# A two-layer attention and expert kernel: loops written out, one gather, and two heads sharing a bank in the second layer

## The chip, the cores and the metric

The kernel runs on one core of a Trainium2 chip. The metric is the device time of one execution in microseconds (us); several executions are timed and their median is given. One further execution is recorded by the profiler.

## The reference

The input x is 2 batches of 1024 tokens of width 128. Two layers follow each other, each of the form x + attention(norm(x)) + ffn(norm(x)), with 16 heads of width 8.

```
layer 0 attention: scores = q k / sqrt(8); the 16 largest of each row keep their value, all others become 0;
                   softmax over the whole row (a zero counts as exp(0)); weighted sum of v; output projection
layer 0 ffn:       8 experts with 256 tokens each, given by an index table: gather tokens, W1, gelu, W2,
                   times a combine weight of (token, expert), added up at the token's place (first 1024 tokens)
layer 1 attention: plain softmax attention with the same shapes
layer 1 ffn:       one linear layer on x and W, both quantized in blocks of 32 to a 4-bit float grid
```

## The kernel before

Each engine has its own program, and semaphores tie them together; the order of work on an engine is written out by hand. Both layers go through normalization, projection (q and k are split into three bf16 parts, which are stored to the scratch tensors `q_d` and `k_d` and loaded again as rows for the matmuls), attention, and an output stage.

**Units and slots.** Attention works in 64 units a layer: one head, one batch, and one half (512) of its queries. `heads` (L297) runs eight units, each in a slot, per turn (or pass) `g`: two heads (`PAIR`), two batches, two halves, in the order that `place` (L285) gives. The first turn is written out, the seven others are a hardware loop (`Fori`, L301) on every engine, and three slots at the end finish what is under way. A unit passes through several slots: its scores and row maxima in the first, its shifted and exponentiated scores one and two slots later, its division three slots later.

**One unit.** `scores` (L1077): TensorE computes scores of 128 queries against 1024 keys, four times, into the two halves of `S`. VectorE finds the row maxima (L897; in layer 0 the 16 largest by L895, L907, L901). GpSimd turns them into subtrahends in bf16 parts (`subtrahends`), TensorE brings these into rows (L1108), ScalarE copies them behind the queries (L732). `shifted` (L1120): TensorE computes the scores again, transposed and with the subtrahend, for one block of 128 keys at a time into three banks `ring`; ScalarE exponentiates each from there into `E` (L726). Shift `kc` may start once the exponential that last used its bank is done; shift 3 therefore waits for exponential 0, shift 4 for exponential 1. In layer 0 there are masks in between (L1127, L1130, L719, L567). `weigh` (L1143): with 8 value columns and a column of ones as weights, four blocks of keys go to four groups of 32 rows of the bank `pv`, so that four partial sums lie in 4 x 9 rows. ScalarE copies `pv` to `ot` (L743), and `gather` (L1152), called the fold here, adds the four partial sums and turns them back with queries on partitions:

```python
m = pe.matmul(pv[:, t * VW:(t + 1) * VW], ot[:, t * P:(t + 1) * P], fold[:, :],
              start=True, stop=True)
```

ScalarE copies the result (L751), VectorE takes the reciprocal of the ninth column (L918), GpSimd multiplies (L592).

**Order on TensorE in a slot of layer 1** (`slot`, L1282 to L1297): shifts 3 and 4 of one unit, scores 0, shift 5, scores 1, shifts 6 and 7, first half of `weigh`, rows, scores 2, second half of `weigh`, shift 0 of the next unit, scores 3, shift 1, fold, shift 2. ScalarE's order (L815 to L825): exponentials 1 and 2, result copy, exponentials 3 to 7, row copy, copy to `ot`, exponential 0.

**Opening of layer 0.** SyncE issues all loads and stores. It stores the normalized tokens to `xn_d` (L403), then the parts of both batches (`store_parts`), then loads the heads (`load_heads`). GpSimd gathers by indirect DMA (`gather`, L455): weights of six blocks of 128 places, then tokens of sixteen blocks, then weights of ten; it waits for all, copies the weights out (L471), clears `ffn_out` (L472), and then makes the remainders of the values by subtractions (L477), between which ScalarE rounds the value parts (`value_part`, L698). TensorE transposes the gathered tokens (L1178) in slot 0 and ScalarE copies them (L710). The expert's first step stands in slot 0 on TensorE and ScalarE, and the scores of slot 1 stand behind ScalarE's part of it. Six such steps per turn (`expert`) go through layer 0.

**Opening of layer 1.** After `store_parts(1)` SyncE loads the units of four (head, batch) pairs, and then copies part of each to other partitions (`copy_up`, L358), on which the second of two score matmuls works. VectorE quantizes x in twelve steps in the first turn.

## Time and profile before

| | us |
|---|---|
| median of 3 executions (lowest to highest) | 1587.59 (1585.73 to 1590.05) |
| the profiled execution | 1587.38 |
| its span, first to last instruction | 1585.6 |
| TensorE matmuls busy | 1361.6 (86%) |
| VectorE busy | 1285.3 (81%) |
| ScalarE busy | 1084.6 (68%) |
| GpSimd busy | 831.2 (52%) |
| mean granted TensorE clock, share of full speed | 0.947 |

The profile names engines PE (matmuls), PEld (loads of weights into TensorE), DVE (VectorE), ACT (ScalarE), POOL (GpSimd) and SP (SyncE); a q behind a name is the part that issues. L with a number is the line of the kernel. Times are us from the start of the span, the second number of a row of a timeline is its duration, and in brackets stands how long the engine was idle before it and what released it; "issue" there means that nothing in the profile released it. The layer 0 attention runs from about 54 to 1047 us, layer 1 attention from 1121 to 1566.

### The profile page before, as it was taken

What the parts mean: (1) busy time and instruction counts of PE and PEld (TensorE: products, weight loads), DVE (VectorE), ACT (ScalarE), POOL (GpSimd) and SP (SyncE); (2) the same over time, 40 slices, a digit from 0 to 9 for tenths busy, and PEclk for the clock granted to TensorE, in tenths of its full rate; (3) what the DMA queues carried; (4) which work ended last, traced back from release to release, by engine and by line L of the source; (5) the groups of instructions that cost most, each with busy time, mean ns of one, the idle gap of its engine ahead of it and who ended that gap; (6) DMA issues with size and microseconds to landing.
All of it is one profiled execution on the core that took longest, in us unless ns stands there. A gap on an engine that the chain in (4) does not pass through costs nothing.

```text
span 1585.6 us, 34188 instructions
## 1 busy us (share of the span) xinstructions
PE 1361.6 (86%) x9254; PEld 573.3 (36%) x9254; DVE 1285.3 (81%) x1604; ACT 1084.6 (68%) x2188; POOL 831.2 (52%) x2231
## 2 busy tenths in 40 slices
PE   5179988898899898898898898974689999999997
PEld 2124334334344343333333333332133333333333
DVE  7399999799899899899899899815697777777772
ACT  4257776686686686677677687643367777777775
POOL 6657677577677678577668678630132211122220
PEclk9579999899999999999999999997699999999999
DMA  4300000000000000000000000002111111111100
GB/s 106 101 0 23 9 19 20 11 16 23 10 15 23 11 15 23 11 15 18 16 15 16 18 16 1 1 1 92 45 31 39 38 37 37 37 37 37 37 12 27
DMA packets 31880, 42.00 MB, mean 26 GB/s; under 512 B 5185, under 2 KB 15585, under 8 KB 31714
## 3 DMA queue, kind: packets, MB, share of 16 engines
q1 hardware_dynamic: 30690, 38.91, 8.1%
q0 software_dynamic: 1024, 1.12, 0.4%
q8 instruction: 75, 1.23, 0.3%
q14 instruction: 91, 0.75, 0.2%
HBM read 25.86 MB, written 7.86 MB: 21 GB/s over the span
## 4 chain that ended last, share of the span: by engine, by line
PE 62%; issue 13%; ACT 12%; POOL 7%; POOLq 3%; DVE 2%; DVEq 0%; ACTq 0%
PE ring L1120 14%; PE pv L1143 14%; PE pv L1152 6%; PE S L1089 5%; ACT E L726 5%; PE ring L1130 4%; PE ring L1127 4%; PE S L1095 3%; ACT u L719 3%; PE pv L1166 2%; POOL u L567 2%; PE S L1096 2%; PE ring L1214 2%; ACT ot L743 1%; PE ring L1108 1%
## 5 line engine op out<-in xcount | busy, mean ns | idle before, releaser
L726 ACT ACTIVATE E<-ring 128x512 f32<-128x512 f32 x1024 | 579.4, 611 | 209.4 <-PE ring L1130 179.6
L1120 PE MATMUL ring<-Qop,Kop 99*128 99x512 bf16 x1024 | 381.3, 393 | 58.8 <-ACT Qop L732 27.7
L897 DVE TENSOR_REDUCE rowmax<-S 128x1 f32<-128x1024 f32 x256 | 310.5, 1217 | 126.3 <-PE S L1091 126.3
L895 DVE MAX8 top<-S 128x8 f32<-128x1024 f32 x256 | 313.1, 1223 | 88.4 <-PE S L1096 88.3
L567 POOL TENSOR_SCALAR u<-u 128x512 bf16<-128x512 bf16 x512 | 305.1, 614 | 131.3 <-PE ring L1130 130.0
L719 ACT ACTIVATE u<-ring 128x512 bf16<-128x512 f32 x512 | 308.0, 603 | 37.3 <-PE ring L1120 37.1
L907 DVE MATCH_REPLACE8 R<-top,S 128x1024 f32<-128x1024 f32 x256 | 310.5, 1213 | 0.0
L901 DVE MAX8 top<-R 128x8 f32<-128x1024 f32 x256 | 309.1, 1208 | 0.0
L1143 PE MATMUL pv<-E,Vst 128*32 128x512 f32 x2048 | 277.9, 615 | 0.8 <-ACT E L726 0.7
L1120 PEld LDWEIGHTS ring<-Qop,Kop 99*128 99x128 bf16 x1024 | 100.0, 102 | 354.1 <-ACT E L726 188.9
L1127 PE MATMUL ring<-Qop,second 102*128 102x512 bf16 x512 | 201.3, 393 | 0.2
L1130 PE MATMUL ring<-u,neg_ident 128*128 128x512 bf16 x512 | 201.1, 393 | 0.0
L539 POOL TENSOR_SCALAR sub<-rowmax 128x4 f32<-128x4 f32 x64 | 20.1, 314 | 289.7 <-DVE rowmax L897 289.7
L1152 PE MATMUL pv<-fold,ot 128*128 128x9 f32 x1024 | 130.6, 255 | 24.3 <-ACT ot L743 24.3
L1152 PEld LDWEIGHTS pv<-fold,ot 128*128 128x128 f32 x1024 | 126.3, 193 | 56.5 <-ACT ot L743 53.1
L1095 PE MATMUL S<-Kop,Qop 72*128 72x512 bf16 x256 | 101.3, 396 | 51.7 <-ACT qr L767 17.9
L1089 PE MATMUL S<-Kop,Qop 64*128 64x512 bf16 x256 | 101.1, 396 | 22.9 <-DMA u<-Kop 19.7
L732 ACT CAST Qop<-ring 6x512 bf16<-6x512 f32 (+1 forms) x128 | 74.0, 578 | 63.6 <-PE ring L1108 62.4
L743 ACT COPY ot<-pv 128x512 f32<-128x512 f32 x128 | 76.2, 595 | 50.8 <-PE pv L1143 50.8
L1091 PE MATMUL S<-u 64*128 64x512 bf16 x256 | 101.2, 396 | 0.0
L1096 PE MATMUL S<-Kop,Qop 72*128 72x512 bf16 x256 | 100.3, 392 | 0.0
L1127 PEld LDWEIGHTS ring<-Qop,second 102*128 102x128 bf16 x512 | 56.2, 110 | 52.4 <-ACT u L719 6.9
(190 smaller groups left out, 1421.1 us busy)
## 6 DMA issues: line engine op xcount, KB each, us to landing
Qop<-q_d SPq DMA_DIRECT2D x64, 144.0 KB
Kop<-k_d SPq DMA_DIRECT2D x192, 48.0 KB
yT<-in_L_ffn_W_dram SPq DMA_DIRECT2D x16, 256.0 KB, 3.6
u<-Qop SPq DMA_DIRECT2D x32, 128.0 KB, 2.3
q_d<-parts_q SPq DMA_DIRECT2D x12, 256.0 KB, 3.3
k_d<-parts_k SPq DMA_DIRECT2D x4, 768.0 KB, 5.6
u<-Kop SPq DMA_DIRECT2D x32, 64.0 KB, 2.0
out_dram<-x_sb SPq DMA_DIRECT2D x4, 256.0 KB, 2.7
```

The costliest lines, as they stand in the source:

```text
L567: pool.tensor_scalar(u[:, par, kc, :], u[:, par, kc, :], 1.0, 0.0, ALU.min, ALU.max).then_inc(s_ones[l], 1)
L719: act.activation(u[:, par, kc, :], ring[kc % 3][:, :], ACT.Relu, scale=-STEEP).then_inc(s_mask[l], 1)
L726: act.activation(E[:, par, kc, :], ring[kc % 3][:, :], ACT.Exp).then_inc(s_E[l], 1)
L895: dve.max(top[:, par, t, 0:8], S[t % 2][:, :]).then_inc(s_m1[l], 1)
L897: dve.tensor_reduce(rowmax[:, par, t:t + 1], S[t % 2][:, :], AX_X, ALU.max).then_inc(s_m2[l], 1)
L901: dve.max(top[:, par, t, 8:16], R[:, t % 2, :]).then_inc(s_m2[l], 1)
L907: dve.match_replace(R[:, t % 2, :], top[:, par, t, 0:8], S[t % 2][:, :], LOW).then_inc(s_mr[l], 1)
L1120: pe.matmul(ring[kc % 3][:, :], Kop[k][b][0:KROWS, kc * P:(kc + 1) * P], Qop[k][b][0:KROWS, half * CH:(half + 1) * CH], start=True, stop=True,
L1127: pe.matmul(ring[kc % 3][:, :], second[0:XROWS, :], Qop[k][b][0:XROWS, half * CH:(half + 1) * CH], start=False, stop=False, skip_group_che ...
L1130: pe.matmul(ring[kc % 3][:, :], neg_ident[:, :], u[:, par, kc, :], start=False, stop=True, skip_group_check=True).then_inc(s_A[l], 1)
L1143: m = pe.matmul(pv[32 * j:32 * j + 32, :], Vst[b][:, kc, :], E[:, par, kc, :], start=(kc < 4), stop=(kc >= 4), skip_group_check=True)
L1152: m = pe.matmul(pv[:, t * VW:(t + 1) * VW], ot[:, t * P:(t + 1) * P], fold[:, :], start=True, stop=True)
```

## The change

Four things change.

1. `heads` writes out all eight turns, and `load_heads` likewise; every wait is then on a constant. The increment of a counter that waits on a register had on VectorE and GpSimd (L264) goes with it.
2. A scratch row holds 128 token values and 8 combine weights, put there by a store of its own; sixteen gathers bring both. The weights are copied out behind the subtractions of the value parts, and ScalarE's first exponential waits for that. ScalarE rounds the second value parts ahead of its copies of the gathered tokens.
3. The parts of one batch are stored (k first), awaited, and the units of both heads loaded, before the next batch. In layer 1 the order is by batch, half and head, so two units that follow each other are two heads on the same queries; loads wait per unit, and the copies to other partitions come behind both loads of a batch.
4. In layer 1 the two units of such a pair add up in one bank: the first head's values and ones stand in weight columns 0 to 8, the second's in columns 9 to 17 (`Vst_up`), so `weigh_pair` starts the accumulation with the first and ends it with the second. One copy to `ot`, one fold with 18 columns, one result copy, one reciprocal and one division follow per pair of slots.

```diff
--- before.py
+++ after.py
...
-        xn_d = dram("xn_d", [SRC, D], F32)
+        xn_d = dram("xn_d", [SRC, D + EXPERTS], F32)
...
+        Vst_up = [sb(f"Vst_up{b}", [P, KC, 32]) for b in range(BATCH)]
...
+        def place(s, lag, l=0):
 
             j = (s - lag) % TURN
+            if l == 1:
+                return j % 2, j // SLOTS, j % SLOTS // 2
             return j // SLOTS, j % SLOTS // 2, j % 2
...
         def heads(eng, slot):
 
-            for s in range(TURN):
-                slot(0, s, True, False)
-            with eng.Fori(1, HEADS // PAIR) as g:
+            for g in range(HEADS // PAIR):
                 for s in range(TURN):
-                    slot(g, s, False, False)
+                    slot(g, s, g == 0, False)
             for s in range(LAG_LAST):
                 slot(HEADS // PAIR, s, False, True)
...
-            def store_parts(l):
-
-                for b in range(BATCH):
-                    cols = slice(b * SEQ, (b + 1) * SEQ)
-
-                    sp.wait_ge(s_ph[l], 4 * (b + 1))
-                    sp.wait_ge(s_p2[l], 4 * (b + 1))
-                    for i in range(PARTS):
-                        sp.dma_start(q_d[l][:, i, :, cols], parts[0][:, i, cols]).then_inc(s_qkd[b][l], 16)
-                    sp.dma_start(k_d[l].rearrange("c p t -> p c t")[:, :, cols], parts[1][:, :, cols]) \
-                        .then_inc(s_qkd[b][l], 16)
+            def store_parts(l, b):
+
+                cols = slice(b * SEQ, (b + 1) * SEQ)
+
+                sp.wait_ge(s_ph[l], 4 * (b + 1))
+                sp.wait_ge(s_p2[l], 4 * (b + 1))
+                sp.dma_start(k_d[l].rearrange("c p t -> p c t")[:, :, cols], parts[1][:, :, cols]) \
+                    .then_inc(s_qkd[b][l], 16)
+                for i in range(PARTS):
+                    sp.dma_start(q_d[l][:, i, :, cols], parts[0][:, i, cols]).then_inc(s_qkd[b][l], 16)
...
             def load_heads(l):
-                for k in range(PAIR):
-                    for b in range(BATCH):
-                        if k == 0:
-                            sp.wait_ge(s_qkd[b][l], N_STORE)
+                for b in range(BATCH):
+                    store_parts(l, b)
+                    sp.wait_ge(s_qkd[b][l], N_STORE)
+                    for k in range(PAIR):
                         load_unit(l, k, k, b)
                 if l == 1:
+                    for b in range(BATCH):
+                        for k in range(PAIR):
+                            copy_up(0, k, b)
+                for g in range(1, HEADS // PAIR):
+                    if l == 1:
+                        for b in range(BATCH):
+                            for k in range(PAIR):
+
+                                sp.wait_ge(s_D[1], (TURN * (g - 1) + SLOTS * b + 2 + k + 1) * KC)
+                                load_unit(l, g * PAIR + k, k, b)
+                            for k in range(PAIR):
+                                copy_up(g, k, b)
+                        continue
                     for k in range(PAIR):
                         for b in range(BATCH):
-                            copy_up(0, k, b)
-                with sp.Fori(1, HEADS // PAIR) as g:
-                    for k in range(PAIR):
-                        for b in range(BATCH):
-
-                            wait(sp, (s_A if l == 0 else s_D)[l], g * (TURN * KC) + KC * (SLOTS * k + 2 * b + 2 - TURN))
+
+                            wait(sp, s_A[l], g * (TURN * KC) + KC * (SLOTS * k + 2 * b + 2 - TURN))
                             load_unit(l, g * PAIR + k, k, b)
-                            if l == 1:
-                                copy_up(g, k, b)
                             if l == 0 and k == 0 and b == 0:
 
                                 wait(sp, s_mo, g * MOE_STEPS - MOE_STEPS + 2)
...
             load_w2(0)
+            sp.dma_start(xn_d[:, D:D + EXPERTS], a["L0_ffn_combine_weights"]).then_inc(s_cwd, 16)
             sp.wait_ge(s_xn[0], TILES)
-            sp.dma_start(xn_d.rearrange("(t p) d -> p t d", p=P), xn[:, 0:SRC // P, :]).then_inc(s_xnd, 16)
+            sp.dma_start(xn_d.rearrange("(t p) d -> p t d", p=P)[:, :, 0:D], xn[:, 0:SRC // P, :]).then_inc(s_xnd, 16)
             sp.wait_ge(s_pad, 3 * PAIR * BATCH)
-            store_parts(0)
 
 
             load_heads(0)
...
 
             pool.wait_ge(s_w, N_LOADED)
-            for j in range(EARLY_WEIGHTS):
-                gather(j, wg, a["L0_ffn_combine_weights"], s_wg)
             pool.wait_ge(s_xnd, 16)
+            pool.wait_ge(s_cwd, 16)
             for j in range(CCH):
                 gather(j, xg, xn_d, s_xg)
-            for j in range(EARLY_WEIGHTS, CCH):
-                gather(j, wg, a["L0_ffn_combine_weights"], s_wg)
-            pool.wait_ge(s_wg, 16 * CCH)
-            for e in range(EXPERTS):
-                pool.tensor_copy(wcol[:, 2 * e:2 * e + 2], wg[:, 2 * e:2 * e + 2, e])
             pool.memset(ffn_out, 0.0)
             pool.drain()
...
                     pool.wait_ge(s_Vpart, 2 * i + b + 1)
                     pool.tensor_tensor(v_left[b], v_of[b] if i == 0 else v_left[b], Vpart[b][:, :, :, i, 0:HD],
                                        ALU.subtract).then_inc(s_Vleft, 1)
+            pool.wait_ge(s_xg, 16 * CCH)
+            for e in range(EXPERTS):
+                m = pool.tensor_copy(wcol[:, 2 * e:2 * e + 2], xg[:, 2 * e:2 * e + 2, D + e])
+            m.then_inc(s_wcol, 1)
...
+                def fill_pair(g, b):
+
+                    if g > 0:
+                        pool.wait_ge(s_pv[1], TURN * (g - 1) + SLOTS * (b + 1))
+                    for k, dst in ((0, Vst[b][:, :, 0:HD]), (1, Vst_up[b][:, :, VW:VW + HD])):
+                        cols = slice((PAIR * g + k) * HD, (PAIR * g + k + 1) * HD)
+                        pool.tensor_copy(dst, v_sb[:, b * KC:(b + 1) * KC, cols]).then_inc(s_V[1], 1)
...
                         .then_inc(s_o[l], 1)
+
+                def divide_pair(i):
+
+                    pair = i // 2
+                    par = pair % 2
+                    pool.wait_ge(s_rd[1], pair + 1)
+                    src = res[:, par, 0:NRES2].rearrange("p (t k w) -> p t k w", t=QT, k=PAIR)[:, :, :, 0:HD]
+                    r = rden2[:, par, :, :].unsqueeze(3).broadcast_to([P, QT, PAIR, HD])
+                    t0 = i % TURN // 2 * QT
...
                     else:
-                        values()
+                        if s in (1, 5) and not last:
+                            fill_pair(g, s // SLOTS)
                         lagged(1, subtrahends)
-                        lagged(3, divide, g, s, 3)
+                        if s % 2 == 0 and has(first, last, s, 3):
...
             for b in range(BATCH):
                 value_part(0, b)
+            for b in range(BATCH):
+                value_part(1, b)
             act.wait_ge(s_gT, 1)
             for c in range(NCH):
                 act.copy(gT[:, c * CH:(c + 1) * CH], (ring + [pv])[c][:, :]).then_inc(s_gTc, 1)
-            for i in range(1, PARTS):
-                for b in range(BATCH):
-                    value_part(i, b)
+            for b in range(BATCH):
+                value_part(2, b)
...
                     wait(act, (s_A if l == 0 else s_D)[l], KC * i + kc + 1)
+                    if l == 0 and kc == 0 and isinstance(i, int) and i == 0:
+                        act.wait_ge(s_wcol, 1)
...
+                def copy_pair_result(i):
+
+                    pair = i // 2
+                    act.wait_ge(s_res[1], pair + 1)
+                    if pair >= 2:
+                        act.wait_ge(s_o[1], pair - 1)
+                    act.copy(res[:, pair % 2, 0:NRES2], pv[:, 0:NRES2]).then_inc(s_rv[1], 1)
...
                         lagged(2, exps, 2)
-                        lagged(3, copy_result)
+                        if s % 2 == 0 and has(first, last, s, 3):
+                            copy_pair_result(i - 3)
                         lagged(2, exps, 3)
                         lagged(2, exps, 4)
                         lagged(2, exps, 5)
                         lagged(2, exps, 6)
                         lagged(2, exps, 7)
                         lagged(1, to_rows, 1)
-                        lagged(2, copy_sums)
+                        if s % 2 == 1:
+                            lagged(2, copy_sums)
                         lagged(1, exps, 0)
...
+                def reciprocal_pair(i):
+
+                    pair = i // 2
+                    dve.wait_ge(s_rv[1], pair + 1)
+                    if pair >= 2:
+                        dve.wait_ge(s_o[1], pair - 1)
+                    den = res[:, pair % 2, 0:NRES2].rearrange("p (t k w) -> p t k w", t=QT, k=PAIR)[:, :, :, HD]
+                    dve.reciprocal(rden2[:, pair % 2, :, :], den).then_inc(s_rd[1], 1)
...
-                        if t == (2 if l == 0 else 0) and has(first, last, s, LAG_DIVIDE[l]):
+                        if l == 1:
+                            if t == 2 and s % 2 == 0 and has(first, last, s, 3):
+                                reciprocal_pair(i - 3)
+                        elif t == 2 and has(first, last, s, LAG_DIVIDE[l]):
                             reciprocals(i - LAG_DIVIDE[l], (s - LAG_DIVIDE[l]) % 2)
...
 
+                def weigh_pair(i, par, k, b, kcs):
+
+                    if kcs[0] == 0:
+                        pe.wait_ge(s_V[1], 2 * (2 * (i // TURN) + b) + 2)
+                        if k == 0 and i >= 2:
+                            pe.wait_ge(s_rv[1], i // 2)
+                    pe.wait_ge(s_E[1], KC * i + kcs[-1] + 1)
+                    for kc in kcs:
+                        j = kc % 4
+                        m = pe.matmul(pv[32 * j:32 * j + 32, :], (Vst, Vst_up)[k][b][:, kc, :], E[:, par, kc, :],
+                                      start=(k == 0 and kc < 4), stop=(k == 1 and kc >= 4), skip_group_check=True)
+                    if kcs[-1] == KC - 1:
+                        m.then_inc(s_pv[1], 1)
+
+                def gather_pair(i):
+
+                    w = PAIR * VW
+                    pe.wait_ge(s_ot[1], i // 2 + 1)
+                    for t in range(QT):
+                        m = pe.matmul(pv[:, t * w:(t + 1) * w], ot[:, t * P:(t + 1) * P], fold[:, :],
+                                      start=True, stop=True)
...
                     def values(j, lag, kcs):
+                        if l == 1:
+                            k, b, half = place(s, lag, 1)
+                            weigh_pair(j, (s - lag) % 2, k, b, kcs)
+                            return
...
                         lagged(1, shift, 1)
-                        lagged(2, sums)
+                        if s % 2 == 1 and has(first, last, s, 2):
+                            gather_pair(i - 2)
                         lagged(1, shift, 2)
```

## Rows read from the trace of the kernel before

**Rows 1.** The page, part 4: the chain that ended last, shares by engine.

```profile
PE 62%; issue 13%; ACT 12%; POOL 7%; POOLq 3%; DVE 2%; DVEq 0%; ACTq 0%
```

**Rows 2.** Timeline of VectorE, layer 0: first maxima of slots, start and duration first.

```profile
168.79 1.22 DVE L895 MAX8 top<-S 128x8 f32<-128x1024 f32 x1
183.82 1.22 DVE L895 MAX8 top<-S 128x8 f32<-128x1024 f32 x1
...
910.96 1.23 DVE L895 MAX8 top<-S 128x8 f32<-128x1024 f32 x1 [2.19 <-PE S L1096]
...
1011.75 1.22 DVE L895 MAX8 top<-S 128x8 f32<-128x1024 f32 x1
```

**Rows 3.** Timeline of TensorE at the end of the loop's first pass.

```profile
301.66 0.60 PE L1095 MATMUL S<-Kop,Qop 72*128 72x512 bf16 x1 [2.94 <-issue]
```

**Rows 4.** DMA view, stretches 296:304, 303:411, 1240:1550: queue: packets, MB, share.

```profile
q8 instruction: 2, 0.03, 1.5%
...
q8 instruction: 6, 0.10, 0.4%
...
q1 hardware_dynamic: 6636, 10.33, 12.0%
```

**Rows 5.** Timeline of VectorE, layer 1: first row maximum of two turns that follow.

```profile
1180.86 1.22 DVE L897 TENSOR_REDUCE rowmax<-S 128x1 f32<-128x1024 f32 x1 [1.19 <-PE S L1091]
...
1234.31 1.22 DVE L897 TENSOR_REDUCE rowmax<-S 128x1 f32<-128x1024 f32 x1 [1.06 <-PE S L1091]
```

**Rows 6.** Windows: us, busy of PE, PEld, DVE, ACT, POOL, PEclk, DMA, GB/s.

```profile
303.00:411.00 108.00, 97.71 (x725) 43.38 (x724) 101.41 (x123) 78.22 (x158) 77.40 (x196) 0.96 0.04 14
1240.00:1550.00 310.00, 308.19 (x2041) 118.72 (x2040) 225.73 (x233) 245.96 (x513) 63.13 (x305) 1.00 0.12 33
```

**Rows 7.** Timeline of the opening of layer 0.

```profile
26.68 1.29 POOL L458 DMA_INDIRECT E<-xn_d,idx  x1 [0.30 <-issue]
...
46.74 0.94 POOL L458 DMA_INDIRECT E<-xn_d,idx  x1 [0.30 <-issue]
...
64.37 1.03 POOL L471 COPY wcol<-wg 128x2 f32<-128x2 f32 x8 [4.19 <-DMA wg<-ffn_combine_weights_dram,idx]
...
69.05 2.19 POOL L477 TENSOR_TENSOR hot<-v_sb,x 128x1024 f32<-128x1024 f32 x1 [2.77 <-issue]
...
80.49 0.61 PE L1095 MATMUL S<-Kop,Qop 72*128 72x512 bf16 x1 [17.92 <-ACT qr L767]
```

**Rows 8.** Timeline of the opening of layer 1.

```profile
1089.48 1.94 SPq L341 DMA_DIRECT2D q_d<-parts_q  x3
...
1104.23 0.71 SPq L352 DMA_DIRECT2D Qop<-q_d  x1
...
1113.18 0.56 SPq L361 DMA_DIRECT2D u<-Qop  x1
...
1120.75 0.58 PE L1089 MATMUL S<-Kop,Qop 64*128 64x512 bf16 x1 [19.74 <-DMA u<-Kop]
```

**Rows 9.** DMA view, whole span: issues, KB each, median us to landing.

```profile
k_d<-parts_k SPq DMA_DIRECT2D x4, 768.0 KB, 5.6
...
xn_d<-xn SPq DMA_DIRECT2D x1, 512.0 KB, 3.2
wg<-ffn_combine_weights_dram,idx POOLq DMA_INDIRECT x16, 3.4
```

**Rows 10.** Timeline of a slot of layer 1, TensorE and ScalarE.

```profile
1277.94 0.39 PE L1120 MATMUL ring<-Qop,Kop 99*128 99x512 bf16 x1
...
1278.81 0.96 PE L1152 MATMUL pv<-fold,ot 128*128 128x9 f32 x8
...
1279.62 0.81 PE L1120 MATMUL ring<-Qop,Kop 99*128 99x512 bf16 x3
1280.04 0.60 ACT L726 ACTIVATE E<-ring 128x512 f32<-128x512 f32 x1 [0.39 <-PE ring L1120]
...
1280.60 2.58 ACT L726 ACTIVATE E<-ring 128x512 f32<-128x512 f32 x5
```

40 lines of the change are left out of this document (22 added, 18 removed).

## The prediction

> **What bounds the kernel now.** I read the chain of waits on the page first: TensorE holds 62% of the 1585.6 us span, and 13% is "issue", time in which an engine waits for nothing that the profile shows [rows 1]. In a kernel of long loops that share is worth placing, so the timeline of VectorE came next, one row at the first row maximum of a pass. In the first layer the last pass gives seven slots in 1011.75 - 910.96 = 100.79 us, and the first, which is written out already, gives its eighth slot in 183.82 - 168.79 = 15.03. A pass without disturbance is therefore 115.82. The six passes that end in a jump back take 910.96 - 183.82 = 727.14, 121.2 each [rows 2]. The reader is to see the 5.4 us in between, at the end of each pass: the first scores of the next pass start after TensorE stood 2.94 idle, with "issue" as the releaser, and take 0.60 [rows 3]. The DMA view shows what happens there. In the 8 us around that point two blocks of code come in on q8, as many as otherwise in 36 us: in 303 to 411 six cross in 108 us [rows 4].
>
> The second layer is another regime. A pass takes 1234.31 - 1180.86 = 53.45, 6.68 a slot [rows 5], TensorE is busy 308.19 of 310.00 [rows 6], so its jump back costs nothing, and no instruction queue moves a packet in that stretch: q1 is the only one listed [rows 4]. Here TensorE's own order of work is the bound, and only less of it helps.
>
> The third thing is two openings in which the loops stand still: slot 1 of the first layer starts its scores at 80.49 after 17.92 idle [rows 7], and the second layer starts its scores at 1120.75 after 19.74 idle for a DMA [rows 8].
>
> **Loops written out, first layer.** Six jumps back go. 727.14 - 6 x 115.82 = 32.2 us, slower matmuls behind the gap included [rows 2]. What is late next there is the slot's own work, which is what 115.82 already measures. That straight code comes in without a stall I read from the undisturbed slots, during which six blocks arrive [rows 4]; if two of the six places stalled anyway, the term would be 21. Register arithmetic that goes with the loops I count at nothing, as it hides behind TensorE's work in the second layer's loop (308.19 of 310.00); ends 0 and -2. Term -32, ends -21 and -34.
>
> The Trainium skill (Runtime: NRT & Kernel Launch, Instruction fetch mechanics) says that a taken branch outside the fetched window stops the engine for a fetch while straight code is streamed ahead; by that the first layer gains. It also says that nothing but two cache lines is held. By that the second layer's jump would refetch as well, and no packet in 310 us does [rows 4]; by the rule its jumps would be a gain too, by the row they are none, and the sum goes by the row.
>
> **Loops written out, second layer.** No gain at the jumps. Its code now has to arrive: in 310 us there are 2041 matmuls and 2040 loads [rows 6], 88 a slot, some 80 after the change, 5120 for 64 slots. In 303 to 411 there are 725 and 724 for six blocks, 241 a block [rows 4, 6], so that is 21 blocks on q8, one in three slots; I cost them at nothing, hidden as the six are, and take the other case as a rival.
>
> **One gather, and the order of the opening.** GpSimd now gathers tokens and weights in one row. Before, six weight gathers stand ahead of the sixteen token gathers and ten behind; the token gathers start at 26.68 and the last at 46.74 for 0.94. Then come ten more, a wait of 4.19, eight copies of 1.03, a clearing, and after 2.77 of "issue" the first subtraction at 69.05 [rows 7]. After, the clearing follows the last token gather: 46.74 + 0.94 + 0.9 (the clearing, between the copies' end at 65.40 and 69.05 - 2.77 = 66.28) + 2.77 = 51.4. That is 17.7 earlier. From this subtraction to the scores of slot 1 it is 80.49 - 69.05 = 11.44, through ScalarE's copies of the value parts and the first expert step. ScalarE now also copies the four gathered banks in between, 512 columns each, 0.60 as an exponential of that size [rows 10], 2.4 in all; they fit between its value copies, since each of these waits for GpSimd. I take 0.3 of them, ends 0 and 2.4. The copies of the weights move behind the subtractions, where only the first exponentials, a slot later, wait. Loads of batch 0 go ahead of the stores of batch 1, so slot 0 starts some us earlier and stays ahead of this chain. Unknown is the 2.77: if it is a pause after the gathers' landing rather than after the clearing, the subtraction comes (69.05 - 64.37) = 4.7 after landing, 46.74 + 0.94 + 3.4 + 4.7 = 55.8, a gain of 13.3; without any pause it is 20.5. I take 17.7 - 0.3 = 17.4, as the row has it behind the clearing.
>
> The weights must be in the scratch rows before the first gather: one more store of 1024 rows of 32 bytes, issued by SyncE in the time in which it waits for the normalized rows. The nearest rows are the store of xn_d, 1024 rows in 3.2 us, and the weight gathers, 128 rows in 3.4 [rows 9]. By the first it is there by 18, by eight of the second, one after the other, by 15 + 27 = 42 instead of 26. I take the first: as many rows from one issue. The Trainium skill (DMA: Bandwidth & Descriptors, Specifications) puts the least size at line rate at 512 bytes and has smaller writes done as read-modify-write; by it the store is dearer than xn_d's, and the sum by it lies towards the second end.
>
> **Two heads in one bank.** Per pair of slots one of two folds goes, with its copy on ScalarE, one result copy, one reciprocal, one division. Only the fold stands on TensorE: 1279.62 - 1278.81 = 0.81 [rows 10]. The one that stays has 18 columns instead of 9. The trace has no such matmul. Below is 0, if the loading of weights covers it; above, as much again as the whole fold, 0.81; the nearest row for a column is a shift, 0.39 for 512, which makes 8 x 9 x 0.76 ns = 0.05 [rows 10]. I take 0.05.
>
> Without the fold the next matmuls are limited by the ring. Count a slot without it from its shift 0 (1277.94). The fold starts at 0.87; shifts follow each other by (0.81 - 0.39) / 2 = 0.21, so shift 1 is at 0.66 and ends at 1.05, as a single one takes 0.39. Now shift 2 follows at 0.87 and not at 1.68. Shift 3 needs exponential 0, which starts with the end of shift 0 (0.03 behind it, as 1280.04 is behind 1280.01) and takes 0.60, so 1.02: in time at 1.08. Shift 4 needs exponential 1: from 1.08 to 1.68, so it starts at 1.70 and not at 1.29. Of the 0.81, 0.41 is given back. Later exponentials come every (2.58 - 0.60) / 4 = 0.495 [rows 10]: number 2 from 1.58 to 2.18, 3 to 2.67, 4 to 3.17, while a pair of score matmuls stands between shift 4 and shift 5 and another between 5 and 6, so TensorE wants them later than that. So the slot is 6.68 - 0.40 = 6.28, and the other of the pair stays 6.68. VectorE needs four row maxima of 1.22 in it [rows 5]; GpSimd's division waits as before. The first pass of this layer, 1180.86 - 1120.75 = 60.1, is held by other work than TensorE's, so I count the pairs behind it, 28 of 32: 28 x (0.40 - 0.05) = 9.8. Ends 0 (the whole 0.81 given back or spent on columns) and 32 x 0.81 = -26.
>
> **Stores and loads of the second layer's opening.** Before, the store of batch 0 starts at 1089.48 and the first shifted copy leaves at 1113.18, behind all four unit loads; the scores follow 7.57 later [rows 8]. After, the store of batch 1 waits until batch 0 has landed and its two units are issued. Landing: 5.6 behind the k part, which now leaves first, or 5.6 behind the last issue 2 us later, 1095.1 to 1097.1 [rows 9]. A unit takes (1113.18 - 1104.23) / 3 = 3.0 to issue, two 6.0; then the store, 5.6 to 7.6 again, and two more units: first copy at 1112.7 to 1116.7. With fewer transfers ahead of it I give it 6.3 instead of 7.57 to land: scores at 1121, or 1119 to 1124. About +1, ends -2 and +4.
>
> **Sum.** -32.2 - 17.4 - 9.8 + 1 = -58.4, against the profiled execution's own 1587.38 (0.2 below the median of 1587.59): 1529.0.
>
> **Rivals.**
> - The ring gives nothing back, and a pair wins the whole 0.81. For it: ScalarE loses a copy in the same slot. Against: shift 4 is tied to exponential 1 whatever else goes. 28 x 0.41 = 11.5 less: 1517.5.
> - A slot without a fold is as long as one with it, because another wait takes all of its place. Against: ScalarE's eight exponentials at 0.495 and one copy leave room in 6.28. 1539.
> - The weights' store lands at 42, and the gathers move by 16: 1545.
> - The pass ends keep their stalls (they would not be the jump's): 1529.0 + 32.2 = 1561. For it only that "issue" names no cause; against, code comes in exactly there.
> - Slower: the second layer's code, held until now, stalls TensorE at its blocks. 21 blocks at the 5.4 of a pass end are 113 us: 1642. It decides against the change from 58.4 / 5.4 = 11 stalled blocks. Against it are the blocks that cross without one in the first layer [rows 4].
>
> **Chances.** The forecast as summed 0.60; the full fold 0.12; no gain in the second layer 0.10; the late store 0.08; stalls that stay 0.05; stalled code 0.05. All ends on the good side add to -34 - 20.5 - 26 - 2 = -82, 1505; all on the bad to -21 - 13 - 0 + 4 = -30, 1558. I give 1505 to 1558; outside it are part of the fourth and all of the fifth rival and a remainder. This kernel's measurement tells 0.3% (5 us) from nothing. Slower by more than that is 0.05, the last rival from 11 blocks on; 0.02 I leave for that rival at some 11 blocks or several bad ends at once; faster by more 0.93.
>
> **What would show it.** First-layer passes of 116 us, without a pause of 2 to 3 us on all engines at once, and instruction packets spread evenly; no pass may have 121. Instruction packets in the second layer where there are none now, and TensorE still busy over 95% there. Slot lengths alternating 6.7 and 6.3; equal lengths would refute the ring argument, 5.9 the first rival's side. The first subtraction at 51 and slot 1's scores at 63; the second layer's scores 109 to 114 us behind the start of the last full slot of the first, now 1120.75 - 1011.75 = 109.0. The prediction is wrong as a whole if the passes of the first layer keep 121 or the second layer's slots grow beyond 6.7.

## The result, and the profile after

The changed kernel takes 1524.31 us in the median of 4 executions (1521.77 to 1525.85); the kernel before takes 1586.66 beside it. The ratio is 0.9602, interval 0.9584 to 0.9621: 62 us less. The profiled execution took 1524.71, span 1522.9, against 1587.38 and 1585.6, so the span lost 62.7 us. The forecast was 1529.0, 58.4 less.

VectorE's first maxima of slots divide the span into stretches, as [rows 2] and [rows 5] did. Timeline of VectorE, changed kernel: slot 1; first slots of the second and of the last pass of the first layer; its last slot; first slots of three turns of the second layer.

```profile
68.53 1.23 DVE L937 MAX8 top<-S 128x8 f32<-128x1024 f32 x1
...
172.08 1.22 DVE L937 MAX8 top<-S 128x8 f32<-128x1024 f32 x1
...
864.54 1.22 DVE L937 MAX8 top<-S 128x8 f32<-128x1024 f32 x1
...
965.50 1.23 DVE L937 MAX8 top<-S 128x8 f32<-128x1024 f32 x1
...
1075.72 1.23 DVE L939 TENSOR_REDUCE rowmax<-S 128x1 f32<-128x1024 f32 x1 [23.68 <-PE S L1145]
...
1185.90 2.36 DVE L939 TENSOR_REDUCE rowmax<-S 128x1 f32<-128x1024 f32 x2 [0.88 <-PE S L1145]
...
1237.07 1.23 DVE L939 TENSOR_REDUCE rowmax<-S 128x1 f32<-128x1024 f32 x1 [0.88 <-PE S L1145]
```

| stretch, by VectorE's first maxima | before, us | after, us | difference | forecast |
|---|---|---|---|---|
| span start to second pass | 183.82 | 172.08 | -11.7 | -17.4 |
| six passes | 727.14 | 692.46 | -34.7 | -32.2 |
| seven full slots of the last pass | 100.79 | 100.96 | +0.2 | 0 |
| last full slot of layer one to layer two | 109.65 | 110.22 | +0.6 | +1 |
| rest of the span, layer two | 464.2 | 447.18 | -17.0 | -9.8 |

The differences add to -62.6. So the total is near the forecast partly by luck: two of its terms are 6 and 7 us off, the opening and the second layer, and they lie on opposite sides.

Two views of the waits between 184 and 1012 us show what left the passes; columns are us in total, times, longest. First before:

```profile
PE S L1095 <- issue: 16.5, 6, 2.9
```

Six pauses of TensorE for nothing the profile names, one at each jump back, as in [rows 3]. In the changed kernel no such line is left; the view begins with:

```profile
PE ring L1174 <- ACT E L758: 25.8, 56, 0.5
PE pv L1229 <- ACT ot L783: 23.9, 58, 0.7
PE ring L1174 <- ACT Qop L764: 21.8, 51, 0.4
```

The pauses, 16.5 us, are half of what the six passes lost. The other half is slower matmuls, as windows of these passes show, before and after (columns as in [rows 6]):

```profile
183.82:910.96 727.14, 644.50 (x4632) 276.86 (x4633) 672.69 (x818) 519.84 (x1045) 512.94 (x1308) 0.97 0.05 16
172.08:864.54 692.46, 626.67 (x4632) 271.19 (x4632) 670.80 (x818) 517.20 (x1045) 507.09 (x1309) 1.00 0.05 16
```

As many matmuls take 17.8 us less, and the mean granted clock rises from 0.97 to 1.00 of full speed. Behind the pause of 2.94 [rows 3] the granted clock was 0.50, that is 1.2 instead of 2.4 GHz, from 302 to 308 us. Pauses and slower matmuls together are 34.3 of the 34.7.

In the second layer instruction blocks now cross where before only q1 was listed [rows 4]. DMA view and windows of the changed kernel, 1185 to 1490 us:

```profile
q8 instruction: 15, 0.25, 0.3%
q14 instruction: 12, 0.10, 0.1%
```

```profile
1185.00:1490.00 305.00, 297.26 (x1908) 100.13 (x1906) 231.72 (x216) 239.16 (x477) 59.52 (x288) 1.00 0.13 37
```

27 blocks came in, and TensorE was busy 297.26 of 305 us (97.5%) at full granted clock. At the forecast's 241 matmuls and loads a block, the 3814 in this row would make 16 on q8; it has 15, and q14 has 12 smaller ones. On the page the chain moved from TensorE, 62% in [rows 1], towards the others:

```profile
PE 56%; ACT 16%; issue 11%; POOL 10%; POOLq 5%; DVE 2%; DMA 0%; DVEq 0%; ACTq 0%
```

The "issue" that stays is not the jumps'. Part of it stands in the opening, which answers [rows 7]. Timeline of GpSimd:

```profile
27.03 1.28 POOL L467 DMA_INDIRECT E<-xn_d,idx  x1 [8.52 <-DMA xn_d<-xn]
...
47.59 0.94 POOL L467 DMA_INDIRECT E<-xn_d,idx  x1 [0.30 <-issue]
48.53 0.97 POOL L475 MEMSET wout<- 128x1024 f32 x1
54.49 2.22 POOL L480 TENSOR_TENSOR hot<-v_sb,x 128x1024 f32<-128x1024 f32 x1 [4.99 <-issue]
```

and of TensorE:

```profile
53.82 2.79 PE L1253 MATMUL ring<-ident,E 128*128 128x128 f32 x12 [3.98 <-DMA E<-xn_d,idx]
...
63.97 0.63 PE L1149 MATMUL S<-Kop,Qop 72*128 72x512 bf16 x1
...
65.95 0.61 PE L1149 MATMUL S<-Kop,Qop 72*128 72x512 bf16 x1 [0.93 <-ACT qr L807]
```

The gathers ran as forecast; the pause behind the clearing is 4.99 and not 2.77.

A slot of the second layer without a fold and the start of one with it, TensorE, beside [rows 10]:

```profile
1240.93 0.39 PE L1174 MATMUL ring<-Qop,Kop 99*128 99x512 bf16 x1
...
1241.57 0.82 PE L1174 MATMUL ring<-Qop,Kop 99*128 99x512 bf16 x3
1242.65 0.39 PE L1174 MATMUL ring<-Qop,Kop 99*128 99x512 bf16 x1 [0.25 <-ACT E L758]
...
1243.93 0.60 PE L1174 MATMUL ring<-Qop,Kop 99*128 99x512 bf16 x2
1244.47 1.06 PE L1211 MATMUL pv<-E,Vst_up 128*32 128x512 f32 x8
...
1247.01 0.39 PE L1174 MATMUL ring<-Qop,Kop 99*128 99x512 bf16 x1
...
1247.88 0.97 PE L1221 MATMUL pv<-fold,ot 128*128 128x18 f32 x8
1248.69 0.81 PE L1174 MATMUL ring<-Qop,Kop 99*128 99x512 bf16 x3
...
1250.40 0.85 PE L1174 MATMUL ring<-Qop,Kop 99*128 99x512 bf16 x2
1251.18 1.07 PE L1211 MATMUL pv<-E,Vst 128*32 128x512 f32 x8
...
1253.72 0.39 PE L1174 MATMUL ring<-Qop,Kop 99*128 99x512 bf16 x1
```

From shift 0 to shift 0 it is 6.08 without and 6.71 with the fold, where every slot was 6.68; a fold of 18 columns takes 0.81, as one of 9 did.

### The profile page after: what moved, and what is told of

Read it like the earlier page. It is cut to its first block, busy times and chain, and to the rows that moved or that the text cites. A ratio compares the mean times of both kernels' runs of the same rounds, so it can differ in the third digit from the quotient of the medians.

```text
span 1522.9 us, 26890 instructions
## 1 busy us (share of the span) xinstructions
PE 1321.5 (87%) x8998; PEld 538.4 (35%) x8998; DVE 1283.1 (84%) x1572; ACT 1064.1 (70%) x2124; POOL 802.7 (53%) x2187
## 4 chain that ended last, share of the span: by engine, by line
PE 56%; ACT 16%; issue 11%; POOL 10%; POOLq 5%; DVE 2%; DMA 0%; DVEq 0%; ACTq 0%
PE ring L1174 11%; PE pv L1211 8%; ACT E L758 8%; PE pv L1197 6%; PE S L1143 4%; PE ring L1184 4%; PE ring L1181 4%; POOL u L582 4%; ACT u L749 3%; PE pv L1229 3%; PE S L1149 3%; PE pv L1241 2%; PE S L1150 2%; ACT Qop L764 2%; PE ring L1289 2%
## 5 line engine op out<-in xcount | busy, mean ns | idle before, releaser
L1174 PE MATMUL ring<-Qop,Kop 99*128 99x512 bf16 x1024 | 373.1, 390 | 68.3 <-ACT E L758 38.1
L939 DVE TENSOR_REDUCE rowmax<-S 128x1 f32<-128x1024 f32 x256 | 306.9, 1221 | 113.1 <-PE S L1145 112.9
L1174 PEld LDWEIGHTS ring<-Qop,Kop 99*128 99x128 bf16 x1024 | 96.4, 99 | 373.1 <-ACT E L758 160.8
L1181 PE MATMUL ring<-Qop,second 102*128 102x512 bf16 x512 | 197.6, 386 | 0.2
L1184 PE MATMUL ring<-u,neg_ident 128*128 128x512 bf16 x512 | 197.0, 385 | 0.0
L1197 PE MATMUL pv<-E,Vst 128*32 128x512 f32 x1024 | 138.3, 613 | 0.7 <-ACT E L758 0.7
L554 POOL TENSOR_SCALAR sub<-rowmax 128x4 f32<-128x4 f32 x64 | 17.8, 279 | 213.5 <-DVE rowmax L939 213.5
L1229 PE MATMUL pv<-fold,ot 128*128 128x9 f32 x512 | 67.8, 259 | 25.9 <-ACT ot L783 25.9
L1229 PEld LDWEIGHTS pv<-fold,ot 128*128 128x128 f32 x512 | 61.9, 191 | 56.0 <-ACT ot L783 56.0
L783 ACT COPY ot<-pv 128x512 f32<-128x512 f32 x96 | 57.5, 599 | 27.2 <-PE pv L1211 26.0
```

The lines of the kernel that those rows point to most:

```text
L939: dve.tensor_reduce(rowmax[:, par, t:t + 1], S[t % 2][:, :], AX_X, ALU.max).then_inc(s_m2[l], 1)
L1174: pe.matmul(ring[kc % 3][:, :], Kop[k][b][0:KROWS, kc * P:(kc + 1) * P], Qop[k][b][0:KROWS, half * CH:(half + 1) * CH], start=True, stop=True,
L1181: pe.matmul(ring[kc % 3][:, :], second[0:XROWS, :], Qop[k][b][0:XROWS, half * CH:(half + 1) * CH], start=False, stop=False, skip_group_che ...
L1184: pe.matmul(ring[kc % 3][:, :], neg_ident[:, :], u[:, par, kc, :], start=False, stop=True, skip_group_check=True).then_inc(s_A[l], 1)
L1197: m = pe.matmul(pv[32 * j:32 * j + 32, :], Vst[b][:, kc, :], E[:, par, kc, :], start=(kc < 4), stop=(kc >= 4), skip_group_check=True)
```

## Experiments

The runs were made on different chips (before: 1589.53 for e1 to e4, 1586.70 for e5 to e8, 1592.01 for e9 to e12), so totals are compared by their ratio to before.

### The loops: e1, e3, e4

e1 changes `heads` and the loop of `load_heads` and nothing else:

```diff
-            with eng.Fori(1, HEADS // PAIR) as g:
+            for g in range(HEADS // PAIR):
                 for s in range(TURN):
-                    slot(g, s, False, False)
+                    slot(g, s, g == 0, False)
...
-                with sp.Fori(1, HEADS // PAIR) as g:
+                for g in range(1, HEADS // PAIR):
```

> The kernel before with nothing changed but the loops: every loop over pairs of heads written out, in both layers and on all engines. Theory A (TensorE waits for its instructions where the first layer's loop jumps back, six times): about 1553 us, 32 to 36 less than before, because the six passes of the first layer become 115 to 117 us instead of 119 to 123; the second layer's turns stay at 53.45. Rival B (register waits and register addresses cost time in every slot): the gain is over 40 us and the second layer's turns fall below 53.2. Rival C (the passes end late for another reason, the gain seen in the changed kernel comes from the opening or the stores): less than 15 us.

Measured: 1554.38, ratio 0.9782 (0.9755 to 0.9809). The six passes take 694.41 us, 32.7 less; one has 117.81, the others 114.9 to 116.1. The turns of the second layer stay at 53.47, except one of 55.50 at whose start the granted clock was low (0.59 from 1145 to 1151 us). Theory A.

e3 and e4 give `heads` a switch, set for the first layer, on the four compute engines (e3) or on TensorE alone (e4):

```diff
-        def heads(eng, slot):
+        def heads(eng, slot, straight=False):
...
-                heads(pe, slot)
+                heads(pe, slot, l == 0)
```

> The kernel before with the loops of the four compute engines written out in the first layer alone; the second layer keeps its loops, and SyncE keeps its loops in both. Theory A (only the first layer's loop refetches): within 1.5 us of e1, about 1553. Rival (the second layer's jump costs too, behind other work): e1 is faster than this by 3 us or more.

Measured: 1551.54, ratio 0.9772 (0.9748 to 0.9795), passes 34.1 less, turns 53.47 with the loop. As e1: the second layer's jump costs nothing.

> The kernel before with the first layer's loop written out on TensorE alone; VectorE, ScalarE, GpSimd and SyncE keep their loops. Theory A1 (TensorE's own instructions come late at the jump): nearly all of the gain of e1, 28 us or more, about 1555. Rival A2 (every engine's instructions come late at its jump and the slowest of them sets the end of the pass): less than 15 us of gain, and TensorE's pause at the end of a pass turns into a wait for another engine.

Measured: 1562.71, ratio 0.9843 (0.9821 to 0.9864), 27 us less; by its profile the passes lost 23.8. Both theories missed: TensorE holds most of the gain, but not nearly all. What stays is in the waits of VectorE between 183 and 986 us:

```profile
DVE top L902 <- PE S L1103: 27.7, 36, 1.2
DVE top L902 <- issue: 8.3, 6, 1.5
```

and of GpSimd:

```profile
POOL u L574 <- issue: 11.7, 5, 2.4
```

VectorE, whose loop still jumps, stands 1.4 us at each of its six jumps, and GpSimd 2.3 at five. So these engines pause at their own jumps too. In the kernel before, neither has such a line at its jumps, so TensorE's pauses cover theirs as long as they are there, and without them 9 to 10 us of the others' remain over six passes (703.3 us, against 694.4 and 693.0 in e1 and e3).

### Opening and pairing apart: e2

Loops as in e1, with the new opening of both layers; the second layer's heads one by one, as before.

> Loops written out as in e1, plus the new opening of both layers (combine weights in the gathered row, one gather, stores and loads batch by batch, the third value part behind the gathered copies); the second layer still handles each head by itself. If the terms add: 1541 us, that is e1 less 13, and the changed kernel is 17 less than this one. If the forecast's size of the pairing (9.8) was right and the rest of the second layer's gain came from writing its loop out: 1534 us, and turns of 53.2 or less in the second layer.

Measured: 1542.41, ratio 0.9699 (0.9673 to 0.9726), 12 us under e1. Slot 1 begins at 67.58 instead of 81.37 (e1), and the turns stay at 53.47. From its first maximum to the end of its span the second layer takes 465.5 us, against 464.2 before and 447.18 in the changed kernel. So the 17 us there come with the pairing and the order of units that goes with it, and not with the other changes. By ratio the whole changed kernel is 15 us faster than this one, where 17 were expected if the terms add.

### The price of a fold: e12, e5, e7, e6

e12 adds a fold of no use in the slots without one:

```diff
+                        if s % 2 == 0 and not last and i >= 4:
+                            wait(pe, s_E[1], KC * (i - 1) - 2)
+                            for t in range(QT):
+                                pe.matmul(ring[2][:, t * PAIR * VW:(t + 1) * PAIR * VW], ot[:, t * P:(t + 1) * P],
+                                          fold[:, :], start=True, stop=True)
                         lagged(1, shift, 2)
```

> The changed kernel with a fold of no use in every slot of the second layer that has none: the same eight matmuls on the 18 columns, into a ring bank that the next shift overwrites, with no copy and no division behind it. It prices the fold alone. Forecast (0.81 for the fold less 0.41 given back by the wait at shift 4, 0.40 net): +12 us over some 30 slots. By the changed kernel's trace (slots of 6.72 with and 6.08 without a fold on TensorE): +19 us, every slot 6.7.

Measured: 1539.12, ratio 0.9674 (0.9654 to 0.9693), 11 us more than the changed kernel by ratio; the second layer from its first maximum on took 459.9, 12.7 more. That is near the forecast's net price (+12) and far from the slot lengths (+19), but part of it is the first turn, 1.3 shorter here. The later turns have 53.19 instead of 51.17: 0.50 a slot, between the forecast's 0.40 and the 0.63 of the slot lengths. So the idle fold takes back 2.0 of the 2.3 us a turn that the pairing won. TensorE, a slot with the idle fold:

```profile
1241.47 0.39 PE L1174 MATMUL ring<-Qop,Kop 99*128 99x512 bf16 x1
...
1242.34 0.96 PE L1380 MATMUL ring<-fold,ot 128*128 128x18 f32 x8
...
1244.86 0.72 PE L1174 MATMUL ring<-Qop,Kop 99*128 99x512 bf16 x2
1245.51 1.06 PE L1211 MATMUL pv<-E,Vst_up 128*32 128x512 f32 x8
...
1248.05 0.39 PE L1174 MATMUL ring<-Qop,Kop 99*128 99x512 bf16 x1
```

6.58 instead of 6.08. Shifts 6 and 7 take 0.65 to the weighing; without a fold it is 1244.47 - 1243.93 = 0.54, with a fold and its copy 1251.18 - 1250.40 = 0.78. A fold thus has a second price behind the wait at shift 4: it stands ahead of shift 2, so ScalarE's exponential 2 comes late, and TensorE waits for exponentials once more in front of shift 7; ScalarE's copy of the result adds to it.

e5 and e7 test where these waits come from. e5 swaps shift 4 and the first scores in slots without a fold:

```diff
-                        lagged(2, shift, 4)
+                        if s % 2 == 0:
+                            lagged(2, shift, 4)
                         phase1(0)
+                        if s % 2 == 1:
+                            lagged(2, shift, 4)
```

> The changed kernel with one swap on TensorE in the second layer: in the slots without a fold the first scores go ahead of shift 4, where shift 4 was seen to wait 0.25 us for exponential 1. Theory L (the stall is a local one, work put in front of it takes it away): 0.25 less a pair, 7 to 8 us less over the layer, and a slot without a fold of 5.83 us on TensorE instead of 6.08. Theory C (the eight exponentials run back to back from shift 0 on, one each 0.51 us, and through three banks they pace TensorE down to shift 7): no change within 1 us; the 0.25 turns up again as a wait of shift 5, 6 or 7.

Measured: 1523.05, ratio 0.9597 (0.9555 to 0.9638): no change. The turn is 51.05 instead of 51.17. TensorE:

```profile
1239.54 0.88 PE L1174 MATMUL ring<-Qop,Kop 99*128 99x512 bf16 x2
...
1240.67 0.72 PE L1174 MATMUL ring<-Qop,Kop 99*128 99x512 bf16 x2
```

Two shifts that do not wait take 0.60. The first two behind the scores (4 and 5) now take 0.88, and shifts 6 and 7 take 0.72: the wait moved to the later shifts. Theory C.

e7 moves the real fold behind shift 2:

```diff
+                        lagged(1, shift, 2)
                         if s % 2 == 1 and has(first, last, s, 2):
                             gather_pair(i - 2)
-                        lagged(1, shift, 2)
```

> The changed kernel with the fold of the second layer one step later on TensorE: behind shift 2 instead of ahead of it. In the slots with a fold ScalarE now waits 0.39 us for shift 2 and TensorE later 0.24 us in front of shift 7. Theory C (the same chain of exponentials): both waits go, 0.24 less a pair, 7 to 8 us less over the layer, slot with a fold of 6.48 us on TensorE instead of 6.72. Rival (TensorE is full in that slot, or the copy of the fold's result comes later and the weighing waits for it): no change within 1 us, or slower.

Measured: 1518.08, ratio 0.9568 (0.9522 to 0.9613). The intervals overlap, but the turn is 50.20 instead of 51.17, 0.24 a pair, every turn behind the first alike, and the span is 6.1 less. ScalarE's first three exponentials now follow each other, where it stood 0.39 ahead of the third, and TensorE's last two shifts are as short as without a fold:

```profile
1246.53 1.58 ACT L758 ACTIVATE E<-ring 128x512 f32<-128x512 f32 x3
```

```profile
1249.30 0.60 PE L1174 MATMUL ring<-Qop,Kop 99*128 99x512 bf16 x2
1249.83 1.06 PE L1211 MATMUL pv<-E,Vst 128*32 128x512 f32 x8
```

Theory C again, shown from its other end.

e6 wanted to start the chain earlier in the slots without a fold:

```diff
+                        if s % 2 == 0:
+                            lagged(2, values, LAST_KC[0:2])
+                            lagged(1, shift, 0)
+                            lagged(2, values, LAST_KC[2:4])
+                        else:
...
```

> The changed kernel with shift 0 moved up on TensorE in the second layer, ahead of the slots without a fold: it goes between the fifth and sixth and the last two of the eight weighings instead of behind them, so ScalarE's eight exponentials begin about 0.5 us earlier against TensorE's work. Theory C (the chain of exponentials from shift 0 to shift 7 paces the slot): 0.25 less a pair, 7 to 8 us less over the layer, slot without a fold of 5.83 us on TensorE. Theory L (local stall at shift 4 for another reason than the start of the chain): less than 1 us.

Measured: 1553.54, ratio 0.9784 (0.9743 to 0.9825), 29 us slower than the changed kernel. Both theories missed, since the edit had a price of its own:

```profile
1246.36 1.05 PE L1211 MATMUL pv<-E,Vst 128*32 128x512 f32 x4
1247.35 0.39 PE L1174 MATMUL ring<-Qop,Kop 99*128 99x512 bf16 x1
1247.67 1.05 PE L1211 MATMUL pv<-E,Vst 128*32 128x512 f32 x4
```

Four matmuls of the weighing take 1.05, where eight took 1.06. The turn grows to 55.08, 0.98 a pair. On the chain of exponentials it decides nothing.

### The openings: e8, e9, e11, and all together: e10

e8 moves GpSimd's clearing and the drain behind it ahead of the gathers:

```diff
+            pool.memset(ffn_out, 0.0)
+            pool.drain()
             pool.wait_ge(s_xnd, 16)
...
             for j in range(CCH):
                 gather(j, xg, xn_d, s_xg)
-            pool.memset(ffn_out, 0.0)
-            pool.drain()
```

> The changed kernel with GpSimd's clearing of the expert output and the drain behind it moved ahead of the sixteen gathers. Theory W (the drain waits until the gathers ahead of it have landed, that is the 4.99 us pause ahead of the first subtraction): the first subtraction starts right behind the last gather, at about 49 instead of 54.5, the first maximum of slot 1 comes 2.5 us earlier, and the run is 2 to 3 us shorter. Rival T (the pause belongs to GpSimd behind sixteen gathers, whatever comes next): the subtraction stays at 53 or later and the time within 1 us.

Measured: 1521.44, ratio 0.9575 (0.9534 to 0.9616). Timeline of GpSimd:

```profile
47.57 0.94 POOL L467 DMA_INDIRECT E<-xn_d,idx  x1 [0.31 <-issue]
48.54 2.21 POOL L480 TENSOR_TENSOR hot<-v_sb,x 128x1024 f32<-128x1024 f32 x1
```

There is no pause left, and slot 1 begins at 64.43 instead of 68.53; the intervals of the two totals overlap. So the clearing with its drain makes the pause when it stands behind the gathers. That the drain waits for their landing fits the changed kernel: there the first subtraction follows at 54.49 on 53.82, when TensorE's wait for the gathered tokens ended, while in e8 it starts at 48.54 and TensorE waits until 53.28. But before, all gathers had landed and the drain still took 2.77 [rows 7]. In e8 clearing and drain stand ahead of a wait of 7.42 us for xn_d, in which a cost of their own would not show. What the drain waits for stays open.

e9 issues the copies of batch 0 into the upper rows as soon as its units are loaded:

```diff
                     for k in range(PAIR):
                         load_unit(l, k, k, b)
-                if l == 1:
-                    for b in range(BATCH):
+                    if l == 1:
                         for k in range(PAIR):
                             copy_up(0, k, b)
```

> The changed kernel with one move on SyncE in the opening of the second layer: the copies into the upper rows for the two units of batch 0 are issued as soon as these are loaded, ahead of the stores and loads of batch 1, instead of behind all of them. In the changed kernel's trace VectorE is done at 1052 and waits 23.7 us for the first scores, which wait for these copies. Theory S (the place in SyncE's order is what makes them late): first scores at 1059 to 1061 instead of 1075, 14 to 17 us less in all, about 1509. Rival (batch 1, now later, is missed at the fifth slot, or another transfer bounds the first scores): under 8 us.

Measured: 1511.90, ratio 0.9492 (0.9471 to 0.9514). From the last full slot to the second layer's first maximum it is 98.25 us instead of 110.22, and no later slot waits for batch 1. Theory S; the stretch is 12 us shorter where 14 to 17 were expected, while the totals give 12 (medians) to 17 (ratios). TensorE's wait ahead of the first scores is 7.32 instead of 22.57:

```profile
1067.26 0.58 PE L1142 MATMUL S<-Kop,Qop 64*128 64x512 bf16 x1 [7.32 <-DMA u<-Kop]
```

The second unit is still issued ahead of the first copies; whether the rest of the wait is that was not tested.

e11 takes the order of the loads before, in the second layer only:

```diff
+                    for b in range(BATCH):
+                        store_parts(l, b)
+                    for k in range(PAIR):
+                        for b in range(BATCH):
+                            sp.wait_ge(s_qkd[b][l], N_STORE)
+                            load_unit(l, k, k, b)
```

> The changed kernel with the order before of SyncE's loads in the second layer's opening alone: both batches stored first, then the four units loaded by head and batch. By the forecast (new order costs 1 us, ends 2 less and 4 more) this is 1 us faster; by the openings of e1 and of the kernel with its first layer written out (107.8 and 108.2 us from the last full slot of the first layer to the second layer's first maximum, against 110.2) 2 us faster. Rival (order of these loads decides nothing): within 0.5 us.

Measured: 1524.73, ratio 0.9570 (0.9549 to 0.9592). The stretch is 108.52, 1.7 less. Over the profiles, five with the old order of loads (before, e1, e3, e4, e11) have 107.8 to 109.7 there, and seven with the new (the changed kernel, e2, e5 to e8, e12) 109.4 to 111.5. So the new order costs some 2 us in that stretch; the totals don't settle it, with medians of 1524.73 and 1524.31 against ratios of 0.9570 and 0.9602.

> The changed kernel with three of these edits together: clearing ahead of the gathers (e8), the fold behind shift 2 (e7) and the early copies of batch 0 (e9). If they add: about 24 us less than the changed kernel, 1500. If the stretches overlap, the gain is below 18.

Measured: 1499.72, ratio 0.9419 (0.9400 to 0.9438), turns of 50.20, slot 1 at 65.35, 95.04 us between the layers. Against the changed kernel that is 25 us by the medians and 29 by the ratios, with 24 expected: the three edits add, and this version is faster than both kernels.

## Why the prediction was right, and where not

**Pass ends.** The mechanism holds: e1 alone moves the passes by 32.7, the forecast was 32.2, slower matmuls behind the gap included. The Trainium skill (Runtime: NRT & Kernel Launch, Instruction fetch mechanics) has a taken branch outside the window stop an engine and straight code stream ahead; the first layer agrees, 16.5 us of TensorE's pauses before and none after. It also has no more than two lines held, 512 instructions by its figures, and in the same section 2048 for TensorE. A turn of the second layer has some 700 matmuls and loads on TensorE (8 slots of 88), and yet no instruction packet comes [rows 4], and the turns are 53.47 with the loop and without. So here the measurement decides against the two lines. The forecast named a pause "on all engines at once" and priced it as one; e4 shows that VectorE and GpSimd pause for themselves, and that writing out TensorE alone leaves 9 to 10 us of the gain behind.

**Second layer's code.** Counted at nothing: right. 27 blocks crossed in 305 us, TensorE busy 97.5%. The slower rival is refuted.

**Opening, -17.4 forecast, -11.7 measured.** This step failed in two places, and a third loss was not part of it. The pause behind the clearing was taken as 2.77 and is 4.99, so the first subtraction came at 54.49 and not at 51.4 (2.2 of the 3.1; the rest is a later last gather). From there to the scores of slot 1 it was 11.46, near the forecast's 11.74; they came at 65.95, 14.5 earlier than before. Then VectorE, by now the later one, still had the fourth tile of slot 0, whose scores stood at 63.97, and began slot 1 at 68.53, only 13.0 earlier. And one slot later in the first pass lost 1.4 at half clock (last section). These make 2.9, 1.5 and, over the whole first pass, 1.3. Of the two readings of the 2.77, the one set aside (13.3 of gain) was nearer. The gathers (27.03 to 48.53) and the weights' store came as forecast. That store took 3.9 us and xn_d 3.4, and the first gather waited for xn_d, not for it; this is near the row taken and far from the second end [rows 9]. The Trainium skill (DMA: Bandwidth & Descriptors, Specifications) has transfers under 512 bytes below line rate, and the trace agrees in direction: 32 KB in rows of 32 bytes took longer than 512 KB in rows of 512. The two also differ in their source, one read from DRAM, so this does not price the short rows alone.

**Pair, -9.8 forecast, -17.0 measured.** The ring argument was right to 0.02: shift 4 was forecast 1.70 behind shift 0 and came 1.72 behind it. The step that failed is the next one, that the later shifts want their exponentials only when these are there. In the slot of 6.68 TensorE had another wait that the fold itself caused, through the 0.39 for which ScalarE stood in front of exponential 2, a figure in [rows 10]. Before, the last two shifts took 0.75 to the weighing:

```profile
1281.33 0.82 PE L1120 MATMUL ring<-Qop,Kop 99*128 99x512 bf16 x2
1282.08 1.07 PE L1143 MATMUL pv<-E,Vst 128*32 128x512 f32 x8
```

and 0.54 now: 0.21 more, which makes 6.08 of the 6.28. With +0.03 in the slot with the fold (0.05 forecast for columns, which cost nothing; what grew by as much is the result copy on ScalarE, 0.18 to 0.21), a pair wins 0.57 and not 0.35. The count was short too: 17.0 is what 30 pairs of 0.57 make, not 28. Six turns give 13.8 of it, the first turn 0.5, and the last turn with the slots behind it 2.8. Slot lengths alternate 6.71 and 6.08; the first rival (a whole 0.81, 5.9) is as far off as the forecast, and the second is refuted.

**Opening of the second layer.** +1 forecast, +0.6 measured, some +2 by the twelve profiles: right in size, within its ends, but not step by step. In the timeline of SyncE the store of batch 1 begins at 1053.87 and its first load at 1063.09, 9.2 later, where 5.6 to 7.6 were forecast, so the first copy leaves 28.0 behind the first store, and not 23.2 to 27.2. That the first store came 1.9 earlier than before, counted from the last full slot, and the scores 5.7 behind the first copy (6.3 forecast) made up for it.

## What to carry over

Before a loop is written out, look at each engine's first instruction behind the jump. A wait for "issue" there may show on one engine alone and hide those of the others, as TensorE's did here (e4); each engine keeps its price until its own loop is gone. A loop whose stretch moves no instruction packets had nothing to give. When work is taken out of a chain that goes back and forth between two engines through few banks, follow the whole round: the wait given back at the next bank and the wait that vanishes later are both in the trace. And read the idle time of the engine that is not the bound, 23.7 us of VectorE here: its releaser, TensorE, itself waited for a DMA, whose place in SyncE's order was worth 12 us (e9).

## What the runs showed of the hardware

Matmuls into several 32-row groups of one bank run beside each other: eight of 512 columns over four groups took 1.06, four over two groups 1.05, so half the groups cost the same time (e6).

TensorE's clock fell at times without a pause of the engine ahead of it. Timeline of the changed kernel in the last slot of the first pass:

```profile
158.41 0.38 PE L1149 MATMUL S<-Kop,Qop 72*128 72x512 bf16 x1
158.62 0.40 PE L1150 MATMUL S<-Kop,Qop 72*128 72x512 bf16 x1
158.84 0.61 PE L1181 MATMUL ring<-Qop,second 102*128 102x512 bf16 x1
159.24 0.63 PE L1184 MATMUL ring<-u,neg_ident 128*128 128x512 bf16 x1
```

Its matmuls go from 0.21 to 0.42 apart, from 2.4 to 1.2 GHz, until 162.85 (granted clock 0.72 on average from 157 to 163); right ahead of it stood 32 matmuls of 27 columns, and from 150 to 157 the engine was busy 6.60 of 7.00 us, without an idle time above 0.40. That slot took 16.44 instead of 15.03. Slots longer by some 1.4 lie at other places in each profile (two each in e1 and e2, five in e7); the one of these that was followed up, at 417 us in e1, shows the same half clock (0.76 on average over 413 to 420). So a single run says little about a difference of 2 us.
